# Cross-attention on one core: the first unit's keys made in the rows where they are read, and a new order of the opening

## Chip, cores and metric

One Trainium2 chip, one of its cores. The metric is device time in microseconds, the median of several executions. Everything is float32 in and out; products that need it are made from a high and a low part in TensorE's fp32r format.

## The reference, cut to what matters

Eight batches; 512 queries and 1601 keys of 256 channels each, 16 heads of 16 channels. Then the output projection, residual and layer norm.

```python
q_ = (q @ Wq + bq).reshape(b, lq, 16, 16)
k_ = (k @ Wk + bk).reshape(b, lv, 16, 16)
v_ = (v @ Wv + bv).reshape(b, lv, 16, 16)
attn = softmax(einsum('bqhd,bkhd->bhqk', q_, k_) / sqrt(16))
out = einsum('bhqk,bkhd->bqhd', attn, v_).reshape(b, lq, 256) @ Wo + bo
x = q + out
return (x - mean(x)) / sqrt(var(x) + 1e-5) * ln_g + ln_b
```

## The kernel before, in words

**Units.** A unit is one group of four heads of one batch: 32 units, unit 0 being batch 0's first group. A group is two pairs `p` of two heads `i`. Each head's channels stand in partitions 64i to 64i+49 of `keys[g]` and `qrys[g]`: 48 rows of products (keys high, high, low against queries high, low, high) and two rows of ones in the keys against two rows of shifts in the queries. The shift is the negated maximum of each query's scores. So each unit is gone through twice: first its maxima (L890, L897 on TensorE into a ring of four PSUM banks, L782 and L785 on DVE), then, for each tile of 128 keys, four scores matmuls (L970), four exponentials on ACT (L706), and four matmuls with the values (L985). The loop over the 416 tiles carries the maxima of later units (about four a tile), the next batch's projections and the last batch's ending in its gaps. It starts with LEAD = 18 maxima done beyond unit 0's 52.

**The plan.** `Plan` (L100) writes out by hand one list of items in the order in which TensorE makes them in the ring: `pq` (queries, L911), `pk` (keys of one half of the channels, four pieces of 402 or 400 columns, six matmuls each, L921), `pv` (values, seven pieces of two key tiles, twelve matmuls each, L931), `Y` and `R` (products for the maxima), `m` (the transpose of the negated maxima, the turn). An item waits until the item four places back in the ring was taken out of its bank, by ACT (kinds in `BY_ACT`) or by DVE.

**The opening.** SP loads x, the weights of queries and keys, three columns of biases, the whole context of batch 0, then the weights of values and of the output (L384 to L392). ACT and DVE split x, weights and context into high and low parts (L603 to L611, L747 to L765). TensorE makes `first`: two `pq`, four `pk` of channels 0 to 127; ACT takes each out twice, as `high` and `whole` (L621 to L632), and DVE subtracts (L762, L769). After the projection each head's 16 channels lie in one run of partitions, so DMAs place them: SP twelve for the queries (L401), ACT eight for the keys' high rows (L693), SP four for their low rows (L410). The first product waits for all of them (L887). Then SP stores keys and queries of the half to DRAM (L348, L343), from where unit 1 is loaded; batch 0's other units and all later batches go by DRAM too (`load_kq`, L355).

**The rest of it.** `second` is three `pv`, before any maximum. `ahead` is groups of 6 maxima and one item (four `pv`, then four `pk` of the other half), 70 maxima in all, with the turn of unit 0 four maxima after its last. SP's program has, in this order: unit 1's load (L419), the wait for the last `pv` to be taken (L420), the store of the values to DRAM (L421), the wait for that store, the load of unit 0's values (L423), unit 0's shifts (`place_shift`, L373, four DMAs at L380 after the wait for the turn), unit 1's values, the context of batch 1, and unit 2's load. POOL clears and sets ones in all four key buffers first (L495), then adds the bias row to the residual, splits batch 1's x, splits and stores the keys of the other half (L566 to L571) and splits batch 1's context.

`bv_wide` and `bo_row`: two small matmuls (L997) fold the value bias into the output bias; DVE adds it (L773) and clears the output bank (L775) before its first maximum.

## Time and profile before

| | us |
|---|---|
| median of 3 runs | 1335.88 |
| lowest, highest | 1331.13, 1342.49 |
| profiled execution, its own time | 1333.78 |
| its span, first to last instruction | 1332.0 |
| mean granted clock of TensorE | 0.971 |

The profiled execution's span is 1.78 us shorter than its time. In the rows, PE is TensorE's matmuls and PEld its weight loads; SPq, ACTq and POOLq are DMA issues by an engine's queue; L numbers are lines of the kernel before. A timeline row merges equal instructions that follow one another (xN) and gives in brackets the idle time before them and what ended it. In a row of a stretch, after its ends and its length, stand busy us and instructions of PE, PEld, DVE, ACT and POOL, then TensorE's granted clock (1.00 for 2.4 GHz, 0.50 for 1.2 GHz), the DMA engines' busy share and GB/s.

### The profile page before, as it was taken

What the parts mean: (1) busy time and instruction counts of PE and PEld (TensorE: products, weight loads), DVE (VectorE), ACT (ScalarE), POOL (GpSimd) and SP (SyncE); (2) the same over time, 40 slices, a digit from 0 to 9 for tenths busy, and PEclk for the clock granted to TensorE, in tenths of its full rate; (3) what the DMA queues carried; (4) which work ended last, traced back from release to release, by engine and by line L of the source; (5) the groups of instructions that cost most, each with busy time, mean ns of one, the idle gap of its engine ahead of it and who ended that gap; (6) DMA issues with size and microseconds to landing.
All of it is one profiled execution on the core that took longest, in us unless ns stands there. A gap on an engine that the chain in (4) does not pass through costs nothing.

```text
span 1332.0 us, 22565 instructions
## 1 busy us (share of the span) xinstructions
PE 1269.7 (95%) x8500; PEld 597.1 (45%) x8500; DVE 1093.9 (82%) x1975; ACT 978.9 (73%) x1908; POOL 404.2 (30%) x334
## 2 busy tenths in 40 slices
PE   5779999999999999999999999999999999999996
PEld 4444454444544445444544454444544445443323
DVE  4668888898888988898788988889888987899913
ACT  4107888778788777777787787877878777887874
POOL 4225010815044330725017240534208160203000
PEclk8668999999999999999999999999999999999998
DMA  5765564733737245552828237372646317380000
GB/s 145 169 173 109 129 128 118 146 103 85 144 100 153 95 98 151 99 113 83 148 96 167 102 75 154 93 143 98 116 130 121 74 41 141 105 155 17 18 1 16
DMA packets 50109, 144.83 MB, mean 109 GB/s; under 512 B 14448, under 2 KB 17008, under 8 KB 50000
## 3 DMA queue, kind: packets, MB, share of 16 engines
q1 hardware_dynamic: 34912, 102.30, 34.5%
q0 software_dynamic: 14832, 40.27, 12.0%
q10 hardware_dynamic: 256, 0.82, 0.4%
q8 instruction: 67, 1.10, 0.4%
q14 instruction: 42, 0.34, 0.1%
HBM read 87.83 MB, written 53.35 MB: 106 GB/s over the span
## 4 chain that ended last, share of the span: by engine, by line
PE 81%; DVE 11%; ACT 3%; DMA 2%; SPq 1%; issue 1%; POOL 0%; DVEq 0%; POOLq 0%
PE psum L985 27%; PE psum L970 26%; DVE mx L782 9%; PE psum L890 9%; PE psum L931 6%; PE psum L921 6%; PE psum L897 2%; ACT probs L706 2%; PE psum L911 2%; PE psum L938 1%; DMA ctx_in<-in_ctxT 1%; PE psum L951 1%; DMA qrys<-negT 1%; SPq L401 1%; PE psum L945 1%
## 5 line engine op out<-in xcount | busy, mean ns | idle before, releaser
L782 DVE TENSOR_REDUCE mx<-psum 128x1 f32<-128x512 f32 x1536 | 973.1, 684 | 149.9 <-PE psum L890 149.1
L706 ACT ACTIVATE probs<-psum 128x512 f32<-128x512 f32 (+1 forms) x1664 | 875.8, 599 | 225.6 <-PE psum L970 205.7
L970 PE MATMUL psum<-qrys,keys 50*128 50x512 f32 (+1 forms) x1664 | 574.8, 440 | 16.0 <-ACT probs L706 9.3
L890 PE MATMUL psum<-keys,qrys 48*128 48x512 f32 x1536 | 545.3, 447 | 11.5 <-DMA keys<-whole 9.9
L970 PEld LDWEIGHTS psum<-qrys,keys 50*128 50x128 f32 (+1 forms) x1664 | 264.0, 182 | 456.0 <-ACT probs L706 414.3
L985 PE MATMUL psum<-probs,vals 128*17 128x512 f32 (+1 forms) x3328 | 439.8, 600 | 0.7 <-ACT probs L706 0.7
L890 PEld LDWEIGHTS psum<-keys,qrys 48*128 48x128 f32 x1536 | 248.0, 189 | 34.5 <-DVE mx L782 15.0
L516 POOL TENSOR_TENSOR high<-whole,zero 128x1604 fp32r<-128x1604 f32 (+1 forms) x21 | 53.2, 2536 | 477.8 <-ACT whole L662 457.5
L985 PEld LDWEIGHTS psum<-probs,vals 128*17 128x17 f32 (+1 forms) x3328 | 55.2, 95 | 129.6 <-issue 115.0
L546 POOL TENSOR_TENSOR rstd<-mv,eps 128x1 f32<-128x1 f32 x32 | 6.1, 189 | 304.0 <-DVE mv L831 304.0
L921 PE MATMUL psum<-ctxT,wparts 128*128 128x402 f32 (+1 forms) x384 | 91.9, 379 | 4.4 <-DVE ctxT L754 4.3
L931 PE MATMUL psum<-wparts,ctxT 128*128 128x256 f32 (+1 forms) x624 | 88.9, 291 | 4.0 <-DVE negT L813 3.7
L931 PEld LDWEIGHTS psum<-wparts,ctxT 128*128 128x128 f32 (+1 forms) x624 | 77.3, 187 | 20.3 <-DVE mx L782 12.0
L921 PEld LDWEIGHTS psum<-ctxT,wparts 128*128 128x128 f32 x384 | 70.7, 200 | 27.1 <-DVE mx L782 14.5
L674 ACT ACTIVATE v_stage<-psum 128x256 f32<-128x256 f32 (+1 forms) x104 | 34.5, 383 | 54.5 <-PE psum L931 47.0
L785 DVE TENSOR_REDUCE mx<-psum 128x4 f32<-128x260 f32 x128 | 51.4, 424 | 20.6 <-PE psum L897 19.1
L519 POOL TENSOR_TENSOR whole<-whole,high 128x1604 fp32r<-128x1604 f32 (+1 forms) x21 | 67.5, 3216 | 1.6
L897 PE MATMUL psum<-keys,qrys 48*128 48x66 f32 x512 | 64.6, 269 | 0.4
L897 PEld LDWEIGHTS psum<-keys,qrys 48*128 48x128 f32 x512 | 60.7, 191 | 5.8 <-DVE mx L782 3.7
L512 POOL TENSOR_TENSOR ctxT<-ctx_in,ctxT 128x3208 fp32r<-128x3208 f32 x7 | 49.5, 7078 | 0.5
L800 DVE RECIPROCAL rden<-psum 128x16 f32<-128x16 f32 x32 | 8.0, 249 | 46.2 <-PE psum L938 46.0
L508 POOL TENSOR_TENSOR ctxT<-ctx_in,zero 128x3208 fp32r<-128x3208 f32 x7 | 38.7, 5526 | 21.0 <-DMA ctx_in<-in_ctxT 21.0
(75 smaller groups left out, 549.2 us busy)
## 6 DMA issues: line engine op xcount, KB each, us to landing
keys<-kparts SPq DMA_DIRECT2D x62, 401.0 KB, 8.7
vunits<-v_stage SPq DMA_DIRECT2D x8, 1768.0 KB, 6.1
vals<-vunits SPq DMA_DIRECT2D x32, 442.0 KB, 5.0
ctx_in<-in_ctxT SPq DMA_DIRECT2D x8, 1604.0 KB, 7.5
keys<-kparts SPq DMA_DIRECT2D x62, 200.5 KB, 7.1
kparts<-high POOLq DMA_DIRECT2D x14, 802.0 KB, 8.1
kparts<-whole POOLq DMA_DIRECT2D x14, 802.0 KB, 10.1
qrys<-qparts SPq DMA_DIRECT2D x62, 128.0 KB, 8.9
```

The source lines that it names most:

```text
L512: pool.tensor_tensor(ctxT[LO][:, :, :], ctx_in[:, :, :], ctxT[HI][:, :, :].bitcast(F32), ALU.subtract).then_inc(ctx_split, 1)
L516: pool.tensor_tensor(high[:, 0:width], whole[:, 0:width], zero[:, 0:1].to_broadcast([P, width]), ALU.add).then_inc(made_high, 1)
L519: pool.tensor_tensor(whole[:, 0:width].bitcast(F32R), whole[:, 0:width], high_f32[:, 0:width], ALU.subtract).then_inc(made, 1)
L706: act.activation(probs[0:rows, s % PBUFS, h * BANK:(h + 1) * BANK], s_bank[n % SBANKS][0:rows, :], ACT.Exp, scale=SCALE).then_inc(probs_re ...
L782: dve.tensor_reduce(mx[u % 2][:, i, p, t, c:c + 1], bank, AX.X, ALU.max).then_inc(dve_took, 1)
L785: dve.tensor_reduce(mx[u % 2][:, i, p, :, WIDE], bank[:, 0:QTILES * EVEN].rearrange("p (t k) -> p t k", t=QTILES)[:, :, 0:REST], AX.X, ALU ...
L890: mm = pe.matmul(bank, qrys[g][rows, p, t * P:(t + 1) * P], keys[g][rows, p, c * BANK:(c + 1) * BANK], start=True, stop=True)
L897: mm = pe.matmul(bank[:, t * EVEN:(t + 1) * EVEN], qrys[g][rows, p, t * P:(t + 1) * P], keys[g][rows, p, WIDE * BANK:WIDE * BANK + EVEN], ...
L921: mm = pe.matmul(bank[:, 0:KWIDE[j]], wparts[pw][:, 1, k, m * P:(m + 1) * P], ctxT[px][:, k, cols], start=(k_mm == 0), stop=(k_mm == len(t ...
L931: mm = pe.matmul(bank[0:w, i * DIM:(i + 1) * DIM], ctxT[pc][:, k, kt * P:kt * P + w], wparts[pw][:, 2, k, :], start=(k_mm == 0), stop=(k_m ...
L970: pe.matmul(s_bank[n % SBANKS][0:w, :], keys[g][rows, p, kt * P:kt * P + w], qrys[g][rows, p, :], start=True, stop=True).then_inc(scores_r ...
L985: mm = pe.matmul(o_bank[32 * h:32 * h + VW, :], vals[g][0:w, kt, h, :], probs[0:w, s % PBUFS, h * BANK:(h + 1) * BANK], start=(kt == 0), s ...
```

## The change

- Two new kinds of items. `fk` and `gk` project the keys of the first unit's first and second pair with weights whose columns hold each head's 16 columns four times (`wk_rows`, made by two copies on ACT and two on DVE, in the room of `keys[3]`). The bank then has every head's channels in all the rows where they are read. `fk` stands in `first` in place of the four `pk`; ACT writes `keys[0][:, 0]` straight from the bank, DVE writes the low rows from bank and high part. `gk` stands in `ahead`; ACT writes `keys[0][:, 1]` and a whole copy, POOL subtracts.
- The twelve DMAs that place keys are gone. The `pk` of the first half, still wanted for storing, go into `ahead`, and POOL makes their low part instead of DVE.
- `ahead` is now 2 maxima before each of four `pk` and four `gk`, then 4 maxima before each of four `pk` of the other half and seven `pv`, and the last ten maxima. `second` is gone.
- Batch 0's context is loaded in two parts by ACT's queue at its start, in place of one by SP's. A small load of the biases in the new row order (`bk_rows`, 128 x 2) is added.
- SP places the first pair's queries high parts first, without waiting for the low part; the queries are stored before the keys. Two DMAs copy rows of ones from `keys[1]`.
- POOL sets ones in buffers 1 and 2 at the start and in 3 after the store of the other half's keys; residual and split of batch 1's x come after that.
- The host lays out the new bias input. SP's program from unit 1's load on is the same.

The diff, cut to its core (indentation cut too; unchanged lines, the new semaphores and the host's lines left out):

```diff
@@ -44,6 +44,7 @@
+CTX_PARTS = [slice(0, KFIRST[2]), slice(KFIRST[2], KP)]
@@ -74,11 +75,12 @@
-BY_ACT = ("pq", "pk", "pv", "n")
...
-FIRST_VALUES, FIRST_MAXIMA = 3, 6
+BY_ACT = ("pq", "pk", "gk", "pv", "n")
...
+SOON, MAXIMA_SOON, MAXIMA_LATER = 2 * KPIECES, 2, 4
@@ -109,17 +111,15 @@
-self.first = self.add([("pq", 0, m) for m in range(HALVES)] + [("pk", 0, 0, j) for j in range(KPIECES)])
-later = [("pv", 0, j) for j in range(VPIECES)] + [("pk", 0, 1, j) for j in range(KPIECES)]
-self.second = self.add(later[:FIRST_VALUES])
-later = later[FIRST_VALUES:]
-self.ahead = range(len(self.items), len(self.items))
-for n in range(0, len(period(0)) + LEAD, FIRST_MAXIMA):
-    self.take_maxima(min(FIRST_MAXIMA, len(period(0)) + LEAD - n))
-    self.add(later[:1])
-    later = later[1:]
-assert not later
-self.ahead = range(self.ahead.start, len(self.items))
+self.first = self.add([("pq", 0, m) for m in range(HALVES)] + [("fk", 0, j) for j in range(KPIECES)])
+later = ([("pk", 0, 0, j) for j in range(KPIECES)] + [("gk", 0, j) for j in range(KPIECES)]
+         + [("pk", 0, 1, j) for j in range(KPIECES)] + [("pv", 0, j) for j in range(VPIECES)])
+start = len(self.items)
+for n, it in enumerate(later):
+    self.take_maxima(MAXIMA_SOON if n < SOON else MAXIMA_LATER)
+    self.add([it])
+self.take_maxima(len(period(0)) + LEAD - self.taken)
+self.ahead = range(start, len(self.items))
@@ -234,6 +235,10 @@
+pair_whole = flat[:, 2048:2048 + KP]
+last_keys = keys[GROUPS - 1][:, :, :].rearrange("p a k -> p (a k)")
+wk_rows = [over(last_keys, part * HALVES * PAIRS * P, HALVES, PAIRS, P) for part in (HI, LO)]
@@ -384,38 +396,42 @@
-with nc.allow_non_contiguous_dma("three columns of biases"):
+with nc.allow_non_contiguous_dma("columns of biases"):
...
-load_ctx(0)
+    sp.dma_start(bk_rows[:, :], bk_rows_in).then_inc(rows_bias_loaded, 16)
...
-sp.wait_ge(first_q_high, HALVES)
-sp.wait_ge(first_q_low, 1)
...
-    for i in range(2):
-        src = slice((PAIRS * p + i) * HD, (PAIRS * p + i + 1) * HD)
-        for part, to in FIRST_RUNS_Q:
+    for part, to in FIRST_RUNS_Q:
+        if part == HI:
+            sp.wait_ge(first_q_high, 1)
+        else:
+            sp.wait_ge(first_q_low, 1)
+        for i in range(2):
+            src = slice((PAIRS * p + i) * HD, (PAIRS * p + i + 1) * HD)
...
-                         ).then_inc(first_low_placed, 16)
+                         ).then_inc(first_q_placed[p], 16)
+sp.wait_ge(first_q_high, HALVES)
+store_first_q()
...
-sp.wait_ge(keys_ones[0], 1)
-for p in range(PAIRS):
-    for i in range(2):
-        src = slice((PAIRS * p + i) * HD, (PAIRS * p + i + 1) * HD)
-        rows = slice(TILE * i + 2 * HD, TILE * i + 3 * HD)
-        sp.dma_start(keys[0][rows, p, :].bitcast(F32), whole[src, :]).then_inc(first_low_placed, 16)
...
-store_first_q()
...
+sp.wait_ge(dve_took, took(plan.at["fk", 0, KPIECES - 1]))
+sp.wait_ge(pair_low, 2 * KPIECES)
+sp.wait_ge(keys_ones[1], 1)
+for i in range(2):
+    rows = slice(TILE * i + PROD, TILE * i + ROWS)
+    sp.dma_start(keys[0][rows, :, :].bitcast(F32), keys[1][rows, :, :].bitcast(F32)
+                 ).then_inc(first_ones_placed, 16)
...
-sp.wait_ge(keys_ones[1], 1)
@@ -558,10 +574,23 @@
-pool.wait_ge(bias_made, 1)
-residual(0)
-pool.wait_ge(act_took, took(plan.at["pq", 0, HALVES - 1]))
-split_x(1)
+for j in range(KPIECES):
+    cols = slice(KFIRST[j], KFIRST[j] + KWIDE[j])
+    pool.wait_ge(act_took, took(plan.at["pk", 0, 0, j]))
+    pool.tensor_tensor(whole[:, cols].bitcast(F32R), whole[:, cols], high_f32[:, cols], ALU.subtract
+                       ).then_inc(first_k_low, 1)
+for j in range(KPIECES):
+    cols = slice(KFIRST[j], KFIRST[j] + KWIDE[j])
+    pool.wait_ge(act_took, took(plan.at["gk", 0, j]))
+    for i in range(2):
+        rows = slice(TILE * i + 2 * HD, TILE * (i + 1))
+        if j or i:
+            pool.wait_ge(pair_low, 2 * j + i)
+        else:
+            pool.wait_ge(first_k_low, KPIECES)
+        pool.tensor_tensor(keys[0][rows, 1, cols], pair_whole[rows, cols],
+                           keys[0][rows, 1, cols].bitcast(F32), ALU.subtract).then_inc(pair_low, 1)
+pool.wait_ge(pair_low, 2 * KPIECES)
@@ -569,6 +598,10 @@
+pool.memset(keys[GROUPS - 1][:, :, :].bitcast(F32), 1.0).then_inc(keys_ones[GROUPS - 1], 1)
+pool.wait_ge(bias_made, 1)
+residual(0)
+split_x(1)
@@ -599,37 +632,54 @@
+for n in range(2):
+    cols = CTX_PARTS[n]
+    act.dma_start(ctx_in[:, :, cols], ctxT_in[0].rearrange("(h p) k -> p h k", p=P)[:, :, cols]
+                  ).then_inc(first_ctx_loaded[n], 16)
...
-act.wait_ge(ctx_loaded, 16)
-for j in range(0, KPIECES, 2):
-    cols = slice(KFIRST[j], KFIRST[j] + 2 * KWIDE[j])
+act.wait_ge(weights_hi, 1)
+for h in range(HALVES):
+    act.activation(wk_rows[HI][:, h, :, :].rearrange("p a (i r d) -> p (a i) r d", i=2, r=4),
+                   wparts[HI][:, 1, h, 0:GROUP * HD].bitcast(F32).rearrange("p (a d) -> p a d", d=HD)
+                   .unsqueeze(2).to_broadcast([P, GROUP, 4, HD]), ACT.Copy).then_inc(rows_hi, 1)
+for n in range(2):
+    cols = CTX_PARTS[n]
+    act.wait_ge(first_ctx_loaded[n], 16)
...
-act.wait_ge(wv_loaded, 16)
-act.activation(wparts[HI][:, 2, :, :], w_in[:, 2], ACT.Copy).then_inc(weights_hi, 1)
...
+act.wait_ge(rows_bias_loaded, 16)
...
-    m = it[2]
+    bank = bank_of(n)
...
+        m = it[2]
...
-        act.activation(q_high0[:, cols].bitcast(F32R), bank_of(n), ACT.Identity, bias=bq_col[:, m:m + 1]
+        act.activation(q_high0[:, cols].bitcast(F32R), bank, ACT.Identity, bias=bq_col[:, m:m + 1]
...
-        act.activation(q_whole0[:, cols], bank_of(n), ACT.Identity, bias=bq_col[:, m:m + 1]
+        act.activation(q_whole0[:, cols], bank, ACT.Identity, bias=bq_col[:, m:m + 1]
+                       ).then_inc(act_took, 1)
+        return
+    j = it[-1]
+    cols = slice(KFIRST[j], KFIRST[j] + KWIDE[j])
+    if it[0] == "fk":
+        act.activation(keys[0][:, 0, cols], bank[:, 0:KWIDE[j]], ACT.Identity, bias=bk_rows[:, 0:1]
+                       ).then_inc(first_k_made, 1)
+    elif it[0] == "gk":
+        act.activation(keys[0][:, 1, cols], bank[:, 0:KWIDE[j]], ACT.Identity, bias=bk_rows[:, 1:2]
+                       ).then_inc(pair_high, 1)
+        act.activation(pair_whole[:, cols], bank[:, 0:KWIDE[j]], ACT.Identity, bias=bk_rows[:, 1:2]
...
-        j = it[3]
-        cols = slice(KFIRST[j], KFIRST[j] + KWIDE[j])
-        if j == 0:
-            act.wait_ge(first_lo, 3)
-        act.activation(high[:, cols], bank_of(n)[:, 0:KWIDE[j]], ACT.Identity, bias=bk_col[:, m:m + 1]
+        m = it[2]
+        act.activation(high[:, cols], bank[:, 0:KWIDE[j]], ACT.Identity, bias=bk_col[:, m:m + 1]
...
-        act.activation(whole[:, cols], bank_of(n)[:, 0:KWIDE[j]], ACT.Identity, bias=bk_col[:, m:m + 1]
+        act.activation(whole[:, cols], bank[:, 0:KWIDE[j]], ACT.Identity, bias=bk_col[:, m:m + 1]
@@ -683,16 +733,13 @@
-act.wait_ge(first_k_high, KPIECES)
-act.wait_ge(keys_ones[0], 1)
-for p in range(PAIRS):
-    for i in range(2):
-        src = slice((PAIRS * p + i) * HD, (PAIRS * p + i + 1) * HD)
-        for to in (0, HD):
-            rows = slice(TILE * i + to, TILE * i + to + HD)
-            act.dma_start(keys[0][rows, p, :].bitcast(F32), high_f32[src, :]).then_inc(first_high_placed, 16)
-for n in list(plan.second) + list(plan.ahead):
-    if plan.items[n][0] in BY_ACT:
+act.wait_ge(wv_loaded, 16)
+act.activation(wparts[HI][:, 2, :, :], w_in[:, 2], ACT.Copy).then_inc(weights_hi, 1)
+for n in plan.ahead:
+    it = plan.items[n]
+    if it[0] == "gk" or it[:3] == ("pk", 0, 0):
+        take_first(n)
+    elif it[0] in BY_ACT:
@@ -748,26 +795,35 @@
-for j in range(0, KPIECES, 2):
-    cols = slice(KFIRST[j], KFIRST[j] + 2 * KWIDE[j])
-    dve.wait_ge(first_hi, 2 + j // 2)
-    made = dve.tensor_tensor(ctxT[LO][:, :, cols], ctx_in[:, :, cols],
-                             ctxT[HI][:, :, cols].bitcast(F32), ALU.subtract)
-    made.then_inc(first_lo, 1)
-dve.wait_ge(first_lo, 3)
+dve.wait_ge(weights_lo, 1)
+for h in range(HALVES):
+    dve.tensor_copy(wk_rows[LO][:, h, :, :].rearrange("p a (i r d) -> p (a i) r d", i=2, r=4),
+                    wparts[LO][:, 1, h, 0:GROUP * HD].bitcast(F32).rearrange("p (a d) -> p a d", d=HD)
+                    .unsqueeze(2).to_broadcast([P, GROUP, 4, HD])).then_inc(rows_lo, 1)
...
-dve.wait_ge(bv_spread, 1)
+for n in range(2):
+    cols = CTX_PARTS[n]
+    dve.wait_ge(first_hi, 2 + n)
+    dve.tensor_tensor(ctxT[LO][:, :, cols], ctx_in[:, :, cols], ctxT[HI][:, :, cols].bitcast(F32),
+                      ALU.subtract).then_inc(first_lo, 1)
...
+dve.wait_ge(rows_bias_loaded, 16)
+for j in range(KPIECES):
+    n = plan.at["fk", 0, j]
+    cols = slice(KFIRST[j], KFIRST[j] + KWIDE[j])
+    dve.wait_ge(item_made, n + 1)
+    dve.wait_ge(first_k_made, j + 1)
+    for i in range(2):
+        rows = slice(TILE * i + 2 * HD, TILE * (i + 1))
+        made = dve.scalar_tensor_tensor(
+            out=keys[0][rows, 0, cols], in0=bank_of(n)[rows, 0:KWIDE[j]], scalar=bk_rows[rows, 0:1],
+            in1=keys[0][rows, 0, cols].bitcast(F32), op0=ALU.add, op1=ALU.subtract)
+    made.then_inc(dve_took, 1)
...
-for j in range(KPIECES):
-    cols = slice(KFIRST[j], KFIRST[j] + KWIDE[j])
-    dve.wait_ge(act_took, took(plan.at["pk", 0, 0, j]))
-    dve.tensor_tensor(whole[:, cols].bitcast(F32R), whole[:, cols], high_f32[:, cols], ALU.subtract
-                      ).then_inc(first_k_low, 1)
@@ -880,11 +936,15 @@
-if it[1:] == (0, 0, 0, 0, 0):
-    pe.wait_ge(first_high_placed, 16 * FIRST_DMAS_HI)
-    pe.wait_ge(first_low_placed, 16 * FIRST_DMAS_LO)
+if u == 0:
...
+    if (t, c, i) == (0, 0, 0):
+        pe.wait_ge(first_q_placed[p], 16 * FIRST_DMAS_Q)
+    if p == 0 and t == 0 and i == 0:
+        pe.wait_ge(dve_took, took(plan.at["fk", 0, min(c + 1, KPIECES - 1)]))
+    elif (t, c, i) == (0, 0, 0):
+        pe.wait_ge(pair_low, 2 * KPIECES)
@@ -915,11 +975,21 @@
-        pe.wait_ge(first_lo, 2 + j // 2)
+        pe.wait_ge(first_lo, 3)
...
+elif it[0] in ("fk", "gk"):
+    j = it[2]
+    p = 0 if it[0] == "fk" else 1
+    pe.wait_ge(rows_hi, HALVES)
+    pe.wait_ge(rows_lo, HALVES)
+    pe.wait_ge(first_lo, 2 + j // 2)
+    cols = slice(KFIRST[j], KFIRST[j] + KWIDE[j])
+    for k_mm, (k, (pw, px)) in enumerate(terms):
+        mm = pe.matmul(bank[:, 0:KWIDE[j]], wk_rows[pw][:, k, p, :], ctxT[px][:, k, cols],
+                       start=(k_mm == 0), stop=(k_mm == len(terms) - 1))
@@ -996,9 +1066,10 @@
-for n in list(plan.second) + list(plan.ahead):
+for n in plan.ahead:
...
+pe.wait_ge(first_ones_placed, 16 * 2)
```

## Rows read from the trace of the kernel before

**Rows 1.** The page: busy time, share of the span and instructions of each engine.
```profile
PE 1269.7 (95%) x8500; PEld 597.1 (45%) x8500; DVE 1093.9 (82%) x1975; ACT 978.9 (73%) x1908; POOL 404.2 (30%) x334
```

**Rows 2.** The chain of waits, 0 to 110 us: start, length (us), what.
```profile
3.79 11.46 DMA ctx_in<-in_ctxT
...
34.59 5.94 DMA keys<-whole
...
85.84 10.20 DMA qrys<-negT
...
96.17 0.80 PE psum L970 x2
```

**Rows 3.** The timeline, 0 to 45 us: start, length, engine, line, operation.
```profile
7.23 1.06 ACT L605 ACTIVATE wparts<-probs 128x1024 fp32r<-128x1024 f32 x1 [1.80 <-DMA probs<-in_L_xattn_Wk]
...
9.69 4.76 PE L911 MATMUL psum<-xT,wparts 128*128 128x512 f32 x12 [9.69 <-DVE wparts L749]
...
18.67 0.67 ACT L621 ACTIVATE o_out<-psum,bq_col 128x512 fp32r<-128x512 f32 x1
...
21.18 1.23 DVE L762 TENSOR_TENSOR o_out<-o_out 128x1024 fp32r<-128x1024 f32 x1 [0.43 <-ACT o_out L623]
...
22.32 0.68 DVE L764 TENSOR_TENSOR wparts<-probs,wparts 128x512 fp32r<-128x512 f32 x1
22.50 9.31 SPq L401 DMA_DIRECT2D qrys<-o_out  x12
22.93 0.57 DVE L769 TENSOR_TENSOR whole<-whole,high 128x402 fp32r<-128x402 f32 x1
...
27.30 0.42 DVE L773 TENSOR_TENSOR bo_row<-psum,bo_row 128x256 f32<-128x256 f32 x1
27.90 0.48 DVE L775 MEMSET psum<- 128x512 f32 x1 [0.18 <-DVE bo_row L773]
...
41.47 3.68 DVE L782 TENSOR_REDUCE mx<-psum 128x1 f32<-128x512 f32 x6 [13.09 <-PE psum L890]
```

**Rows 4.** The timeline, 45 to 110 us.
```profile
49.16 1.67 PE L931 MATMUL psum<-wparts,ctxT 128*128 128x256 f32 x12
...
53.23 1.67 PE L931 MATMUL psum<-wparts,ctxT 128*128 128x256 f32 x12
...
66.15 2.38 PE L921 MATMUL psum<-ctxT,wparts 128*128 128x402 f32 x6
...
68.46 2.96 PE L890 MATMUL psum<-keys,qrys 48*128 48x512 f32 x6
...
76.42 1.36 PE L921 MATMUL psum<-ctxT,wparts 128*128 128x400 f32 x6
...
77.71 0.49 PE L890 MATMUL psum<-keys,qrys 48*128 48x512 f32 x2
...
81.43 3.58 POOL L569 TENSOR_TENSOR probs<-probs 128x1604 fp32r<-128x1604 f32 x1
...
83.72 2.74 SPq L380 DMA_DIRECT2D qrys<-negT  x4
```

**Rows 5.** Busy time by stretch (us; x instructions), granted clock, DMA share, GB/s.
```profile
11.00:12.00 1.00, 1.00 (x4) 0.71 (x4) 0.00 (x0) 0.00 (x0) 1.00 (x2) 1.00 1.03 430
...
49.00:51.00 2.00, 1.90 (x15) 1.71 (x15) 1.90 (x4) 0.13 (x1) 0.00 (x0) 1.00 0.76 262
65.00:68.00 3.00, 3.00 (x8) 2.22 (x8) 2.77 (x5) 0.00 (x0) 0.00 (x0) 0.50 1.01 183
```

**Rows 6.** DMA issues of 0 to 110 us: KB each, median us to landing.
```profile
vunits<-v_stage SPq DMA_DIRECT2D x1, 1768.0 KB, 13.0
...
qrys<-o_out SPq DMA_DIRECT2D x12, 32.0 KB, 2.0
```

**Rows 7.** DMA issues of the whole span.
```profile
vunits<-v_stage SPq DMA_DIRECT2D x8, 1768.0 KB, 6.1
vals<-vunits SPq DMA_DIRECT2D x32, 442.0 KB, 5.0
```

26 lines of the change are left out of this document (18 added, 8 removed).

## The prediction

> **What bounds the kernel now.** I read the busy shares first. TensorE is busy 95% of the span [rows 1]; in the long loop over the 416 key tiles it is the bound, and the change touches nothing there. What is left is the opening. The chain of waits in order of time tells it apart: the context's load is waited for until 15.25, the placing of the first unit's keys until 40.5, and the row of shifts until 96.03; the first scores matmul starts at 96.17 [rows 2]. So everything before 96.17 is what the change can alter, and its worth is the difference in that one moment; from there to the end lie 1235.8 us which I leave as they are. The timeline of 0 to 45 us shows the two halves of the opening's cost: SP needs 9.31 us to issue 12 small placing DMAs, and DVE takes its first maximum at 41.47 [rows 3]. From 41.47 on DVE is what paces: six maxima are 3.68 us [rows 3], and a group of six with a projection of values starts every 4.07 us (49.16, 53.23), so 0.4 us a group beside the maxima [rows 4]. With keys projected at the low clock, TensorE paces instead: 2.38 for the piece and 2.96 for six score products [rows 4].
>
> **The end of the opening: a queue.** SP places the shifts (four issues, 2.74 us from 83.72 [rows 4]) only after it has stored the values, waited for that store and loaded the first unit's. Now the values are projected first, so that store is long done and the shifts wait for the maxima alone. After the change the values are the last of 19 items: the last piece comes after maximum 60, while the shifts' turn comes after maximum 56. The SP program between them is not changed. The store, 13.0 us here beside unit 1's load and 6.1 in the median [rows 6, 7], moves onto the path. This is the part that speaks against the change, and it is in the sum.
>
> **Part by part, the front.** (1) Context leaves SP's queue, where it stood behind three loads of biases and ended at 15.25 [rows 2], and goes in two halves at the head of ACT's. It now runs beside x and the weights. The weights landed at 7.23 and the first matmul began at 9.69, 2.46 later (ACT 1.06, DVE 1.23) [rows 3]. Half of the context is 0.8 MB, 1.9 us at the 430 GB/s of the stretch 11 to 12 [rows 5]. Bounds for the weights' delay: 0 and 3.8 us (all of the context ahead of them). I take 1.3: the first half alone (1.9) can be in the way before the weights, and some of it goes while x is split: weights at 8.5, first matmul at 11.0. The Trainium skill, "DMA: Bandwidth & Descriptors", section "Queues, rings and completion order", says that the DMA engines serve their queues in turn, so another queue gives no bandwidth of its own. No row here has the two loads side by side; without sharing the sum would be 1.3 us less.
> (2) Queries: 12 matmuls, 4.76 [rows 3]: to 15.7. The split of context needs two ACT and two DVE operations, done before 16 if the context lands by 12. The two copies of key weights on ACT and on DVE (256 elements each, not in the trace; bounds 0.2 and 0.7 each by the 512-element forms of 0.6 to 0.7) lie beside the query matmuls. Cost nothing; without that cover 0.8.
> (3) ACT takes the second half of the queries in two operations (0.67 each [rows 3]) to 17.1, DVE subtracts (1.23 [rows 3]) to 18.3. TensorE meanwhile makes the four pieces of keys.
> (4) Gone: eight DMAs from ACT and four from SP that place keys, and with them their landing until 40.5 [rows 2]. In their place ACT writes each piece over all rows (4 x 0.6, beside) and DVE makes the low part by eight operations of 32 partitions from PSUM. That form is not in the trace; nearest is 0.57 for 402 columns [rows 3]; bounds 0.42 (256 columns from PSUM [rows 3]) and 0.69. I take 0.57: 4.6, to 22.9.
> (5) DVE still has the low part of the value weights 0.68, the bias row 0.42 and the clearing of a bank 0.48 [rows 3], some 1.8 with gaps: first maximum at 24.7. Queries for the first pair need four high DMAs (issued from 15) and two low after 18.3, some 0.6 us an issue by 9.31/12 with its later ones slower [rows 3]: 19.6, and 2.0 to land [rows 6]: 21.6. So DVE is later than they are, and the first maximum moves from 41.47 to 24.7, 16.8 us.
>
> **The middle, which grows.** Before, from 41.47 on: eleven pieces (three of them before it) and 70 maxima. After: 4 pieces for storing, 4 for the second pair, 4 of the second half and 7 of values, 19 in all. At the full clock a key piece is 1.36 and two score products 0.49 [rows 4]:
> - groups of 2 maxima and a key piece: 1.36 + 0.49 + 0.1 = 1.95; at half clock 2.38 + 0.98 = 3.36 (two of the six in 2.96 [rows 4]). I take 2.2, one in six at half: 8 x 2.2 = 17.6. DVE has only 1.23 of maxima in it; TensorE paces.
> - groups of 4 maxima and a key piece of the second half: DVE 4 x 0.613 + 0.1 = 2.55: 10.2 for four. At half clock 2.38 + 4 x 0.49 = 4.3.
> - groups of 4 maxima and values: 2.45 + 0.4 = 2.86 by the rows of 4.07: 20.0 for seven. At half clock up to 3.3 + 2.0.
> - the turn of the shifts, DVE some 0.75.
> Sum 48.6: last values at 73.3, taken by ACT 73.7. ACT's two operations on each of the eight pieces (1.2 us) fit in 1.95. POOL subtracts for the stored keys 4 x 0.9 and for the second pair 8 x 0.9 (3.58 for 1604 columns [rows 4]) = 10.8; it is done about when group 8 ends or 2 us later, and the second pair's products begin with maximum 27, after group 10, 6 us on. Cost nothing; uncovered from a POOL time 1.5 times as long. The ones placed by SP and unit 1's load, issued about 43 to 51, land some 10 us before maximum 53.
>
> **The end.** Store of values 6.1 [rows 7] (bounds 4 and 13): 79.8. Load issue 0.4, four shifts 2.74: 82.9. Landing: 10.2 in the chain [rows 2], beside two stores of 802 KB by POOL that are now over by 70; bounds 2.0 [rows 6] and 10.2; the load of values ahead of them takes 5.0 [rows 7] from 2.7 earlier; I take 2.6: 85.5. First scores at 85.7 in place of 96.17: 10.5 us gained. Beyond it nothing is late: the maxima after the last piece (10 x 0.61) end at 80. The ends of the next stage (x split, unit 2's keys) move earlier with it or have more than 10 us.
> The profiled execution took 1333.78 (span 1332.0 and 1.78 around it), 2.1 below the median shown. 1333.8 - 10.5 = **1323.3**.
>
> **The clock.** Granted clock 1.00 (2.4 GHz) in 49 to 51, 0.50 (1.2 GHz) in 65 to 68, and TensorE is busy nearly throughout in both [rows 5]. It rose again by the piece of 1.36 at 76.42 [rows 4]. The Trainium skill, "TensorE: Matmul & The Clock Gate", section "Part 1: The HAM clock gate", says that the throttled state is the default and sustained activity releases it. The stretch 65 to 68 is busy and yet at half; the rule alone would put all 19 groups at full, 2 us below my sum. That row, taken for all, gives the second rival.
>
> **Rivals.**
> 1. Forecast, 1323; own range 1317 to 1329. Chance 0.50.
> 2. Slower: the middle runs at 1.2 GHz. For: before, the key groups did until 74, one of three shown [rows 4, 5]. Against: the value groups did not, and the new groups hold more projection between score products. All at half: 26.9 + 17.4 + 7 x 4.9 = 78.6, 30 more than my 48.6: scores at 116, 1353. It loses the gain from about seven groups at half on; a likely partial case is 1342. Chance 0.13.
> 3. The queue at the end: store 13 and shifts 10.2 as in before [rows 2, 6]. 73.7 + 13 + 3.1 + 10.2 = 100, 1337.6; one of the two alone 1330. For: they are rows. Against: the transfers beside them are gone from that time. Chance 0.14.
> 4. The front does not shorten so far: weights late by all of the context (3.8) and DVE's eight operations at 0.69: 3.5 us more, 1327 to 1329. Chance 0.13.
> 5. Full clock throughout, no sharing, shifts landing in 2.0: 2 + 1.3 + 0.6 less, 1319. Chance 0.10.
>
> **From these.** The chances fall thus against the median of 1335.9, of which about 1% (13 us) can be told from no change: cases 1 and 5 lie at the edge of it. Faster by over 1% 0.30, within 0.59, slower 0.11. Range 1315 to 1339: below it little; above it most of rival 2.
>
> **What would show it.** First maximum near 25, with DVE and not a DMA before it; groups of 1.95 at clock 1.0; last values near 74; in the chain a new DMA piece, the store of values, of about 6 us, then the shifts' landing of under 4; first scores near 86; the rest 1236 us long. Wrong if the first maximum is later than 29, if PEclk shows halves between 25 and 75, or if the loop after the first scores is not the same length.

## Result and profile after

Over twenty executions of each, the changed kernel took 1330.01 us in the median (1320.59 to 1344.22), the kernel before 1336.35 (1329.50 to 1348.79). The ratio is 0.9941, with a 95% interval of 0.9915 to 0.9967: 7.9 us less (4.4 to 11.4), forecast 10.5. A ratio leaves out executions more than 1.5% above the fastest of the same kernel, here the longest of the twenty; the two medians alone differ by 6.3. The time lies in the range; the gain is clear of the noise and under 1%.

The profiled execution is the longest of the twenty, 1344.22 us with a span of 1342.4, and that has to be read first. Its chain of waits (start, length, what) answers to [rows 2]:

```profile
1.75 11.77 DMA probs<-in_L_xattn_Wk
...
16.00 5.16 PE psum L971 x12
...
32.21 2.31 PE psum L981 x6
...
79.59 5.94 DMA vunits<-v_stage
...
88.01 1.76 DMA qrys<-negT
...
89.91 0.80 PE psum L1040 x2
```

The first scores start at 89.91, in place of 96.17: 6.3 us earlier, though the span is 10.4 longer. The timeline of the opening (start, length, engine, line, operation), against [rows 3] and [rows 4]:

```profile
13.54 1.06 ACT L642 ACTIVATE wparts<-probs 128x1024 fp32r<-128x1024 f32 x1 [5.84 <-DMA probs<-in_L_xattn_Wk]
...
23.74 5.24 DVE L820 SCALAR_TENSOR_TENSOR keys<-psum,bk_rows,keys 32x402 fp32r<-32x402 f32 x8
...
30.74 2.41 DVE L838 TENSOR_REDUCE mx<-psum 128x1 f32<-128x512 f32 x4
...
35.18 2.37 PE L981 MATMUL psum<-ctxT,wparts 128*128 128x400 f32 x6
```

The weights landed at 13.5 and not at 7.2; the first maximum is at 30.74 in place of 41.47. The eight operations that make low rows of keys are 0.65 each. A group with a key piece is 3.0 us long at the low clock (2.37 for the piece). Further on:

```profile
44.89 7.94 POOL L591 TENSOR_TENSOR keys<-probs,keys 32x402 fp32r<-32x402 f32 x7
...
49.30 1.36 PE L981 MATMUL psum<-ctxT,wparts 128*128 128x402 f32 x6
...
62.38 1.67 PE L1001 MATMUL psum<-wparts,ctxT 128*128 128x256 f32 x12
...
65.26 1.67 PE L1001 MATMUL psum<-wparts,ctxT 128*128 128x256 f32 x12
...
79.59 0.38 SPq L364 DMA_DIRECT2D vunits<-v_stage  x1
```

At these places the clock is full: 1.36 for a key piece, and the groups of values start every 2.88 us (62.38, 65.26). The store of the values is issued at 79.59, and the chain goes on through it.

The span is 10.4 us longer although the first scores came 6.3 us earlier, so 16.7 us were lost behind them. Busy time by stretch tells where (columns as in [rows 5]: the number behind the POOL column is the granted clock):

```profile
35.00:40.00 5.00, 5.00 (x15) 3.90 (x14) 2.58 (x4) 1.72 (x4) 2.08 (x2) 0.50 0.15 57
130.00:135.00 5.00, 5.00 (x27) 2.33 (x29) 3.75 (x7) 4.04 (x9) 0.00 (x0) 0.50 1.12 188
...
1275.00:1280.00 5.00, 5.00 (x21) 1.03 (x20) 0.00 (x0) 2.95 (x6) 0.00 (x0) 0.50 0.00 0
```

TensorE is busy in all of each stretch and runs at 1.2 GHz. The first of the three is in the opening. Half clock at 130 to 150 and, with a break, at 1270 to 1305 is in the loop, whose program the change does not touch; the trace of before has none at 130 to 150 and some at 1270 to 1275 only. The piece at 130 begins behind a pause: TensorE stood still for 2.27 us until 129.10, waiting for unit 1's shifts, which landed 6.79 us after their last issue. Unit 0's output is taken from its bank at 132.05, against 138.17 before; from there to the end 1210.4 us are left, against 1193.8.

```profile
129.10 0.47 PE L1040 MATMUL psum<-qrys,keys 50*128 50x512 f32 x1 [2.27 <-DMA qrys<-negT]
...
132.05 0.60 ACT L770 ACTIVATE o_out<-psum 128x512 f32<-128x512 f32 x1 [0.86 <-PE psum L1055]
```

### The profile page after: what moved, and what is told of

Same layout as the page of the kernel before. It is cut to its first block, busy times and chain, and to the rows that moved or that the text cites. A ratio compares the mean times of both kernels' runs of the same rounds, so it can differ in the third digit from the quotient of the medians.

```text
span 1342.4 us, 22705 instructions
## 1 busy us (share of the span) xinstructions
PE 1282.8 (96%) x8548; PEld 601.0 (45%) x8548; DVE 1097.5 (82%) x1981; ACT 987.0 (74%) x1922; POOL 413.9 (31%) x345
## 4 chain that ended last, share of the span: by engine, by line
PE 85%; DVE 9%; ACT 2%; DMA 2%; issue 1%; SPq 0%; POOL 0%; DVEq 0%; POOLq 0%
PE psum L1055 28%; PE psum L1040 26%; PE psum L950 9%; DVE mx L838 7%; PE psum L981 6%; PE psum L1001 6%; PE psum L957 2%; PE psum L971 2%; ACT probs L753 2%; PE psum L1008 1%; PE psum L1021 1%; DMA probs<-in_L_xattn_Wk 1%; DMA qrys<-negT 1%; PE psum L1015 1%; PE psum L962 0%
## 5 line engine op out<-in xcount | busy, mean ns | idle before, releaser
L1040 PEld LDWEIGHTS psum<-qrys,keys 50*128 50x128 f32 (+1 forms) x1664 | 266.8, 185 | 467.0 <-ACT probs L753 413.4
L1055 PE MATMUL psum<-probs,vals 128*17 128x512 f32 (+1 forms) x3328 | 448.6, 612 | 0.7 <-ACT probs L753 0.7
L950 PEld LDWEIGHTS psum<-keys,qrys 48*128 48x128 f32 x1536 | 244.4, 187 | 23.1 <-DVE mx L838 9.8
L981 PEld LDWEIGHTS psum<-ctxT,wparts 128*128 128x128 f32 x384 | 68.9, 196 | 24.5 <-DVE mx L838 14.7
L957 PEld LDWEIGHTS psum<-keys,qrys 48*128 48x128 f32 x512 | 60.8, 189 | 5.6 <-DVE mx L838 3.6
L971 PE MATMUL psum<-xT,wparts 128*128 128x512 f32 x96 | 29.6, 451 | 16.0 <-DVE wparts L796 16.0
```

The source lines that it names most:

```text
L950: mm = pe.matmul(bank, qrys[g][rows, p, t * P:(t + 1) * P], keys[g][rows, p, c * BANK:(c + 1) * BANK], start=True, stop=True)
L957: mm = pe.matmul(bank[:, t * EVEN:(t + 1) * EVEN], qrys[g][rows, p, t * P:(t + 1) * P], keys[g][rows, p, WIDE * BANK:WIDE * BANK + EVEN], ...
L971: mm = pe.matmul(bank, wparts[pw][:, 0, k, m * P:(m + 1) * P], xT[px][:, k, :], start=(k_mm == 0), stop=(k_mm == len(terms) - 1))
L981: mm = pe.matmul(bank[:, 0:KWIDE[j]], wparts[pw][:, 1, k, m * P:(m + 1) * P], ctxT[px][:, k, cols], start=(k_mm == 0), stop=(k_mm == len(t ...
L1040: pe.matmul(s_bank[n % SBANKS][0:w, :], keys[g][rows, p, kt * P:kt * P + w], qrys[g][rows, p, :], start=True, stop=True).then_inc(scores_r ...
L1055: mm = pe.matmul(o_bank[32 * h:32 * h + VW, :], vals[g][0:w, kt, h, :], probs[0:w, s % PBUFS, h * BANK:(h + 1) * BANK], start=(kt == 0), s ...
```

## Experiments

Each was run beside the kernel before, on the same chip. The median of before was 1345.24 in the first series, 1335.04 in the second and 1337.65 in the third, so medians of different series are not set against each other; ratios and the moments inside the traces are.

**The changed kernel once more.** No edit.

> The changed kernel once more, for a second trace. Theory (the opening is fixed, the loop's granted clock is not): first maximum at 30.7 and first scores at 89.9 within 0.5 us of the trace shown, while the stretch from the first scores to the end, 1252.5 us there, comes out different, between 1230 and 1250, with fewer half-clock stretches in the loop. Rival (the change itself made the loop longer): the stretch from the first scores to the end is 1250 or more again, and half clock stands at the same places (130 to 150, 1270 to 1305).

```profile
1.75 11.20 DMA probs<-in_L_xattn_Wk
...
77.19 5.94 DMA vunits<-v_stage
...
85.61 1.76 DMA qrys<-negT
```

```profile
29.86 2.41 DVE L838 TENSOR_REDUCE mx<-psum 128x1 f32<-128x512 f32 x4
...
126.10 0.60 ACT L770 ACTIVATE o_out<-psum 128x512 f32<-128x512 f32 x1
```

The weights landed 0.6 us earlier and the first maximum came at 29.86, 0.9 earlier; two of the first eight groups ran at half clock in place of three; the first scores came at 87.50 (the lines end at 85.61 + 1.76). That is 2.4 us from the first trace, more than the half microsecond expected; the opening is not as fixed as the theory had it, and differences of 2 us between single traces have to be read with that in mind. The stretch from the first scores to the end is 1232.7 us (before 1235.8, first trace 1252.5), and from unit 0's output 1194.1 (before 1193.8). The half clock at 130 to 150 and at 1270 to 1305 is gone, and with it the pause in front of 130; some 4 us of half clock stand at 1255 to 1265. The rival falls: this trace has the loop no longer than before. Ratio 0.9867 (0.9798 to 0.9937), 1321.98 to 1338.97.

The twenty executions say the same without a trace: 1320.59 us went with a mean granted clock of 0.990, 1325.15 with 0.986, 1330.94 with 0.982, 1335.82 with 0.974, 1340.21 with 0.973. The line through all twenty loses 1.05 us for each 0.001 of clock (correlation -0.97). So nearly all of the spread of some 20 us goes with the clock.

**Context after the weights.**

```diff
-for n in range(2):
-    cols = CTX_PARTS[n]
-    act.dma_start(ctx_in[:, :, cols], ctxT_in[0].rearrange("(h p) k -> p h k", p=P)[:, :, cols]
-                  ).then_inc(first_ctx_loaded[n], 16)
 act.wait_ge(x_loaded, 16)
...
 act.wait_ge(weights_loaded, 16 * 2)
+for n in range(2):
+    cols = CTX_PARTS[n]
+    act.dma_start(ctx_in[:, :, cols], ctxT_in[0].rearrange("(h p) k -> p h k", p=P)[:, :, cols]
+                  ).then_inc(first_ctx_loaded[n], 16)
```

> ACT issues the two loads of the context only after the weights have landed. Theory (the context beside the weights held them up, 13.5 in place of 7.2): weights at 7.2 to 7.6, first matmul at 10.7 to 11.2 (16.0 before), first maximum at 25.5 to 27, first scores 4 to 5 us before 89.9. Rival (the extra small loads and the row loads by POOL held the weights up, not the context): weights still after 11, first scores within 1.5 us of 89.9. Second rival (the context becomes what is late): weights at 7.3 but the context's low parts only after 18, first maximum at 28 or later, first scores 1.5 to 2.5 us earlier.

```profile
7.75 0.94 ACTq L640 DMA_DIRECT2D ctx_in<-in_ctxT  x2
8.74 1.06 ACT L642 ACTIVATE wparts<-probs 128x1024 fp32r<-128x1024 f32 x1 [3.19 <-issue]
...
11.20 5.46 PE L971 MATMUL psum<-xT,wparts 128*128 128x512 f32 x12 [11.20 <-DVE wparts L796]
...
13.81 1.55 ACT L651 ACTIVATE ctxT<-ctx_in 128x1608 fp32r<-128x1608 f32 x1 [3.26 <-DMA ctx_in<-in_ctxT]
...
27.97 2.41 DVE L838 TENSOR_REDUCE mx<-psum 128x1 f32<-128x512 f32 x4
```

The weights are there at 7.75 and the first matmul starts at 11.20: it was the context that held them up, for 5.2 to 5.8 us, and the first rival falls. But the first half of the context comes at 13.8, DVE's low parts follow from 15.4 to 19.2, and the first maximum is at 27.97, 1.9 before the second trace, where the second rival had it. The first scores come at 85.20. That is 4.7 before the 89.9 which the expectation names, as the theory had it, but only 2.3 before the second trace, so about half of it can be scatter of the opening. The theory is right on the cause, the second rival on what becomes late in its place. Ratio 0.9892 (0.9819 to 0.9965), not to be told from the changed kernel's.

**The kernel before with this part alone.**

```diff
 @block.scalar
+for cols in (slice(0, KFIRST[2]), slice(KFIRST[2], KP)):
+    act.dma_start(ctx_in[:, :, cols], ctxT_in[0].rearrange("(h p) k -> p h k", p=P)[:, :, cols]
+                  ).then_inc(first_ctx_loaded, 16)
...
-act.wait_ge(ctx_loaded, 16)
+act.wait_ge(first_ctx_loaded, 16 * 2)
...
-load_ctx(0)
```

> The kernel before, with only the context loaded in two parts at the head of ACT's queue. Theory (this part of the change, by itself, delays the weights by six microseconds and brings the context less than two earlier): weights at 13 to 13.6 (7.2 before), first matmul at 15.5 to 16.1 (9.7), first key piece at 20.1 to 21.3 (18.7), first maximum 1.5 to 2.5 us later than 41.47. Rival (out of the queue of the bias loads the context comes by 11 and the front gains): first key piece before 18.7 and first maximum before 41.4.

Timeline, and in third place one line of the chain of waits:

```profile
13.26 1.06 ACT L608 ACTIVATE wparts<-probs 128x1024 fp32r<-128x1024 f32 x1 [5.63 <-DMA probs<-in_L_xattn_Wk]
...
20.18 4.55 PE L924 MATMUL psum<-ctxT,wparts 128*128 128x402 f32 x24
...
35.01 3.11 DMA keys<-whole
...
39.06 3.68 DVE L785 TENSOR_REDUCE mx<-psum 128x1 f32<-128x512 f32 x6 [11.61 <-PE psum L893]
```

The weights are late by the same 6.0 us and the first key piece by 1.4, as the theory had it. The four pieces take 4.55 in place of 6.91: TensorE goes into them straight from the queries, and the granted clock is 1.00 from 15 to 25 where before has 0.69 and 0.62. So they end 0.9 earlier than before. The first maximum is 2.4 us earlier and not later: the theory has the wrong sign, and the rival the right one without its reason, for the first key piece is not early. The wait that ends last in front of the maximum is another, the landing of SP's placing of keys. It was issued 0.4 later than before (35.01, 34.59) and landed in 3.11 us in place of 5.94 [rows 2], and that is the gain. The last of ACT's eight placings was issued by 32.3 in place of 34.2; whether that made the landing short is not shown. The gain was gone again by the first scores, at 96.50 against 96.17, behind much the same landing of the shifts (9.84 us). One execution: 1328.90.

**Context by SP, behind the weights.**

```diff
 for n, w in enumerate((Wq, Wk)):
     sp.dma_start(w_in[:, n], w.rearrange("(h p) n -> p h n", p=P)).then_inc(weights_loaded, 16)
+for n in range(2):
+    cols = CTX_PARTS[n]
+    sp.dma_start(ctx_in[:, :, cols], ctxT_in[0].rearrange("(h p) k -> p h k", p=P)[:, :, cols]
+                  ).then_inc(first_ctx_loaded[n], 16)
 with nc.allow_non_contiguous_dma("columns of biases"):
```

The two loads are taken out of ACT's head, and DVE's copy of the value bias goes behind its low parts of the context.

> The changed kernel with the two context loads in SP's queue, behind the weights and ahead of the biases. Theory (DMA engines serve ACT's and SP's loads side by side; in one queue weights come first and the 4 us of bias loads last): weights at 7.2 to 7.6, context whole at 11 to 12, biases at 14.5 to 16, first matmul at 9.7 to 10, first maximum at 25.5 to 27 (29.9 and 30.7 before), first scores 3 to 4.5 us before the 87.5 of the second trace. Rival (the biases now come last and hold the taking of the queries): first queries taken after 17.5, first maximum at 28 or later, gain under 2.

```profile
9.86 1.06 ACT L642 ACTIVATE wparts<-probs 128x1024 fp32r<-128x1024 f32 x1 [4.32 <-DMA probs<-in_L_xattn_Wk]
...
12.22 1.55 ACT L651 ACTIVATE ctxT<-ctx_in 128x1608 fp32r<-128x1608 f32 x1 [0.56 <-DMA ctx_in<-in_ctxT]
...
14.36 1.55 ACT L651 ACTIVATE ctxT<-ctx_in 128x1600 fp32r<-128x1600 f32 x1 [0.59 <-DMA ctx_in<-in_ctxT]
...
26.71 2.41 DVE L838 TENSOR_REDUCE mx<-psum 128x1 f32<-128x512 f32 x4
```

Weights at 9.83, later than the 7.2 to 7.6 expected; the halves of the context at 12.2 and 14.3, where 11 to 12 was expected for the whole; first maximum at 26.71, 3.2 before the second trace, first scores 84.34, also 3.2. The theory holds in its order of landing and its size at the end, not in its moments. Loads issued behind the weights in the same queue still cost them something: 9.83 here against 7.75 where the context was issued only after they had landed, and 9.4, 8.3 and 8.3 in the three later runs that keep this edit. By what mechanism is open. Ratio 0.9908 (0.9876 to 0.9940).

**DVE's three operations later.**

```diff
-dve.tensor_tensor(wparts[LO][:, 2, :, :], w_in[:, 2], wparts[HI][:, 2, :, :].bitcast(F32), ALU.subtract
...
-dve.tensor_tensor(bo_row[:, :], o_bank[:, 0:DIM], bo_row[:, :], ALU.add).then_inc(bias_made, 1)
...
-dve.memset(o_bank, 0.0).then_inc(bank_cleared, 1)
...
 for i in range(len(order) + NORM_LAG):
+    if i == 8:
+        dve.tensor_tensor(wparts[LO][:, 2, :, :], w_in[:, 2], wparts[HI][:, 2, :, :].bitcast(F32), ALU.subtract
...
+        dve.tensor_tensor(bo_row[:, :], o_bank[:, 0:DIM], bo_row[:, :], ALU.add).then_inc(bias_made, 1)
...
+        dve.memset(o_bank, 0.0).then_inc(bank_cleared, 1)
```

> DVE makes the low part of the value weights, the bias row and the cleared bank after its eighth item instead of before its first maximum. Theory (the three operations, 1.7 us with their gaps, stand between the keys' low rows and the first maximum, while TensorE paces the groups that follow): first maximum 1.7 us earlier (28.2 to 29.0), first scores 1.5 to 2 us earlier, and 3 to 4.5 if the shorter pause of TensorE before it also keeps the full clock. Rival (the first maximum is held by the products): under 0.7 us earlier everywhere.

```profile
29.21 2.48 DVE L830 TENSOR_REDUCE mx<-psum 128x1 f32<-128x512 f32 x4
...
30.56 1.37 PE L982 MATMUL psum<-ctxT,wparts 128*128 128x402 f32 x6
...
32.28 1.36 PE L982 MATMUL psum<-ctxT,wparts 128*128 128x400 f32 x6
```

The weights landed at 13.4 here, 0.5 later than in the second trace, and still the first maximum is at 29.21, 0.65 earlier; counted from the weights it is 1.1 earlier. Behind it the key pieces take 1.36 from the first on, and the granted clock is 1.00 from there to 75, where the two traces of the changed kernel have 0.50 until 36 or 41. First scores at 85.68, 1.8 earlier than in the second trace. The theory's 1.7 at the first maximum was too much, its gain at the first scores right. Ratio 0.9878 (0.9828 to 0.9928), and the four times are close together: 1317.65 to 1319.63.

**Three maxima in place of four.**

```diff
-SOON, MAXIMA_SOON, MAXIMA_LATER = 2 * KPIECES, 2, 4
+SOON, MAXIMA_SOON, MAXIMA_LATER = 2 * KPIECES, 2, 3
```

> Three maxima in place of four before each of the last eleven pieces, 21 in place of 10 after them. Theory (the last values, their store of 5.9 us and what SP has behind it stand on the path, and the maxima after them lie beside it): each of the eleven groups 0.4 to 0.5 us shorter, last values taken at 74.5 to 76 (79.6 before), store seen at 80.5 to 82, first scores at 85 to 86.5, 3.5 to 5 earlier. Rival (DVE's maxima are the bound and the store only lies beside them): DVE ends its 70 maxima later than 88 and the first scores come within 1 us of 89.9.

SP's part of the timeline:

```profile
73.30 0.38 SPq L364 DMA_DIRECT2D vunits<-v_stage  x1
84.02 0.34 SPq L382 DMA_DIRECT2D vals<-vunits  x1
84.40 2.70 SPq L392 DMA_DIRECT2D qrys<-negT  x4
```

The values were ready at 73.30, 6.3 before the first trace, whose front this run shares (first maximum at 30.73). But the store took until 84.0, 10.7 us in place of 5.9. POOL's two stores of keys (issued at 64.34, 10.7 to land) and the residual's load (waited for until 79.5) were still under way; in the first trace that load was in when the store was issued, at 79.59. First scores at 88.38: 1.5 earlier, not 3.5 to 5. The theory is right on where the path goes and wrong on the price of a store begun early. Ratio 0.9872 (0.9804 to 0.9939).

**Shifts before the store.**

```diff
+place_shift(0)
 store_v(0)
 sp.wait_ge(v_written, 16)
 load_v(0, 0)
-place_shift(0)
```

> SP places unit 0's shifts before it stores the values. Theory (two things end in the same queue: shifts for the scores, and stored values for the first product with values): first scores at 83 to 85, after the last of the ahead items, but the first matmul with values waits for the load until 90 to 93, so that the loop starts two tiles early and then stands; what is left is a gain of 0 to 2 us at the 20th tile. Rival (only the shifts were late): scores 6 us earlier and the products with values too, the whole 6 us kept.

```profile
77.28 2.70 SPq L392 DMA_DIRECT2D qrys<-negT  x4
...
80.02 0.44 SPq L364 DMA_DIRECT2D vunits<-v_stage  x1
...
81.24 1.00 PE L1040 MATMUL psum<-qrys,keys 50*128 50x512 f32 x2
...
84.50 2.90 PE L971 MATMUL psum<-xT,wparts 128*128 128x512 f32 x6 [2.07 <-POOL xT L519]
...
89.60 1.05 PE L1055 MATMUL psum<-probs,vals 128*17 128x512 f32 x8
```

The scores start at 81.24, 6.3 before the second trace. Then TensorE waits: batch 1's queries (2.90 at half clock) stand in the gap, and their x is split by POOL only until 84.4; the first product with values comes at 89.60, against 93.57 in the second trace. Unit 0's output is taken at 122.12, 4.0 earlier. More is left than the theory gave, two thirds of the rival's 6. One execution: 1319.03.

**Values before the other half's keys.** The order of the kernel before, in the new stage.

```diff
-+ [("pk", 0, 1, j) for j in range(KPIECES)] + [("pv", 0, j) for j in range(VPIECES)])
++ [("pv", 0, j) for j in range(VPIECES)] + [("pk", 0, 1, j) for j in range(KPIECES)])
```

> The seven value pieces before the four pieces of the other half's keys, as in the kernel before, the rest of the change kept. Theory (the store of the values then lies beside the maxima, and the keys' store, which the first exponential waits for, takes its place): shifts placed by 78 to 80 and first scores at 80 to 83, but the first exponential only at 92 to 95, since POOL's two passes (6.5 us) and a store of 10 follow the last key piece at about 77; net 2 to 5 us longer in the opening than the changed kernel. Rival (the keys' store is hidden): first exponential within 1 us of the first scores, 5 us gained.

POOL's part of the timeline:

```profile
82.56 2.86 POOL L595 TENSOR_TENSOR probs<-probs,zero 128x1604 fp32r<-128x1604 f32 x1 [32.57 <-ACT probs L712]
...
89.37 1.28 POOL L549 DMA_DIRECT2D kparts<-probs  x2 [0.30 <-POOL probs L598]
...
105.82 1.88 POOL L516 TENSOR_TENSOR xT<-x_in,zero 128x1024 fp32r<-128x1024 f32 x1
```

The first exponential is at 101.66 and the first product with values at 115.49, 22 us later than in the second trace. The keys' last piece is taken at 82.4, POOL needs 6.5 us for it, stores, and then has the residual, whose load it waits for until 103, in front of batch 1's x: split only from 105.82, and TensorE waits 22.6 us for it. One execution: 1352.21. Expected were 2 to 5 us; the price was four times that and more, since POOL's program hangs on the same piece. Against that, values placed last cost a store of 5.9 us on the path.

**The two edits of the front together.** The two loads as above and, of DVE's three operations:

```diff
-dve.tensor_tensor(wparts[LO][:, 2, :, :], w_in[:, 2], wparts[HI][:, 2, :, :].bitcast(F32), ALU.subtract
...
+    if i == 8:
+        dve.tensor_tensor(wparts[LO][:, 2, :, :], w_in[:, 2], wparts[HI][:, 2, :, :].bitcast(F32), ALU.subtract
```

> The two edits of the front together: context by SP behind the weights, and DVE's three operations after its eighth item. Theory (they act at different places and add up): first maximum at 24.5 to 25.5, full clock from there to 70, first scores at 81 to 83 (87.5 and 89.9 for the changed kernel), a stretch of 1230 to 1236 after them where the clock holds. Rival (the weights landed at 9.8 and not at 7.2 in the one and the key pieces pace in the other, so that they overlap): first maximum at 26 or later, first scores at 84.

```profile
71.36 5.94 DMA vunits<-v_stage
...
79.77 1.76 DMA qrys<-negT
```

First maximum at 25.23, first scores at 81.67, unit 0's output taken at 120.45, and 1191.4 us from there to the end. They add up, and a little more: 5.8 us before the second trace at the first scores, 3.2 and 1.8 singly; the clock is at 1.00 until 70. Ratio 0.9835 (0.9813 to 0.9857), median 1314.97: faster than the kernel before. Its interval does not touch that of the changed kernel's twenty executions (0.9915 to 0.9967), but it lies inside the wide one of its four (0.9798 to 0.9937); that it is faster than the changed kernel rests on the moments in the traces more than on the times.

**With the shifts first, too.** The last kernel and this:

```diff
+place_shift(0)
 store_v(0)
...
-place_shift(0)
```

> The same with unit 0's shifts placed before the values are stored. Theory (two waits end the opening, shifts for scores and stored values for products with values, and the second is the longer by some 4 us less than now): first scores at 76 to 78, first product with values at 84 to 86 (93.6 in the second trace, 89.6 with only this edit), two tiles of scores in between. Rival (the queue order is worth nothing once the front is early, because batch 1's x is split too late): first product with values at 87 or later.

First scores at 74.40, first product with values at 82.88, but unit 0's output only at 119.53, 0.9 before the run above: TensorE is at half clock from 75 to 90, and POOL's split of x is waited for until 77.4. The theory's moments came, a little earlier than written; they brought next to nothing, since this trace was 0.9 ahead already at the first maximum (24.29, 25.23). Ratio 0.9850 (0.9808 to 0.9893), median 1318.52.

**With one group's values apart, and x split sooner.** The last kernel and this:

```diff
 place_shift(0)
-store_v(0)
-sp.wait_ge(v_written, 16)
+sp.dma_start(vunits[0, 0], v_stage[:, 0, :, :, :].rearrange("p t h w -> p (t h w)")).then_inc(first_v_written, 16)
+sp.wait_ge(first_v_written, 16)
 load_v(0, 0)
+sp.dma_start(vunits[0, 1:GROUPS].rearrange("g p n -> p g n"),
+             v_stage[:, 1:GROUPS, :, :, :].rearrange("p g t h w -> p g (t h w)")).then_inc(v_written, 16)
+sp.wait_ge(v_written, 16)
...
+split_x(1)
 pool.wait_ge(bias_made, 1)
 residual(0)
-split_x(1)
```

> The same again, with the first group's values stored and loaded by themselves ahead of the other three groups', and batch 1's x split by POOL before the residual. Theory (the first product with values needs 442 KB, not 1768): the store seen 3 us after its issue and not 6, first product with values 2.5 to 4 us before that of the run before, 81 to 83. Rival (what holds it is the projection at half clock between the first tiles): first product with values within 1 us of that run.

The store of one group is seen 2.67 us after its issue and the first product with values is at 80.64, 2.2 earlier. Unit 0's output is taken at 120.43, no earlier at all: TensorE now waits for unit 2's queries, whose load SP issues behind the values and the next context, and behind that pause, which ends at 102.77, the granted clock is 0.60 from 105 to 110. Of what was waited for between 80 and 115 (engine, line, releaser: us, times, longest):

```profile
PE psum L955 <- DMA qrys<-qparts: 2.8, 1, 2.8
```

Ratio 0.9851 (0.9823 to 0.9879), median of all six 1321.47; by neither is it faster than the two edits of the front alone. The rival falls for the first product with values, and the theory's gain is given back some 20 us later: from here on each wait that is moved out of the opening brings up the next one.

## Why the prediction came out so

The direction came out and the time lies in the range, which from 1315 to 1339 holds the median of before as well and so asked little. Of the mechanism, the middle and the end held in their terms; the front did not, and of the forecast's own signs of being wrong all three came in the first trace: the first maximum later than 29 (30.74, and 29.86 in the second), half clock between 25 and 75 (31 to 41), and a loop of another length. In the second trace the loop's length held. By its own steps:

- *Weights at 8.5 (bounds 7.2 and 11).* Wrong, and outside its bounds: 13.5 and 13.0. This is the step that failed. I had the second half of the context behind the weights; both halves went beside them, and Wk came no sooner than the last of the context. Even the upper bound, all of the context ahead of the weights, was too low, since it went by the 430 GB/s of one short stretch; 5 to 10 of the first trace has 306 GB/s, by which 1604 KB are 5.4 us and not 3.8 (an estimate). Three DMA issues (KB, us to landing) and that stretch:

```profile
ctx_in<-in_ctxT ACTq DMA_DIRECT2D x1, 804.0 KB, 7.8
...
ctx_in<-in_ctxT ACTq DMA_DIRECT2D x1, 800.0 KB, 11.5
...
probs<-in_L_xattn_Wk SPq DMA_DIRECT2D x1, 256.0 KB, 11.8
...
5.00:10.00 5.00, 0.00 (x0) 0.00 (x0) 1.37 (x2) 1.06 (x1) 4.10 (x2) 1.00 1.03 306
```

The Trainium skill, "DMA: Bandwidth & Descriptors", section "Queues, rings and completion order", has the DMA engines serve their queues in turn; the trace agrees that a second queue takes from the first, 11.8 us to landing in place of 5.5. It does not show equal turns: x and both weights, 1024 KB of SP's queue, came in no sooner than ACT's 1604 KB. With the load moved out of the way the weights were back at 7.75. First matmul at 16.0 and not 11.0: 5.0 us of the gain gone, of which the two experiments on it gave back 2.3 and 3.2, because the context is then the later one.
- *Eight operations of DVE, 4.6 us.* 5.24 (0.65 each, bound 0.69). Right within its bounds. With the queries at 5.15 in place of 4.76 and gaps, from first matmul to first maximum 14.7 us, worked out 13.7.
- *Three operations of 1.8 us in front of the first maximum.* Right (29.02 to 30.82); what they did beside that, a pause of TensorE and two or three groups at half clock after it, was not in the sum except by the 2.2 a group.
- *The middle, 48.6 us and 0.4 for ACT.* 48.85 from the first maximum to the store's issue, in the first trace. Right: eight groups of 2.1 in the mean (worked out 2.2), value groups of 2.88 (2.86). POOL needed 1.04 and 1.13 an operation, not 0.9, and hid it as said.
- *The end: 6.1, 3.1, 2.6.* 5.94, 2.5 to the last shift's issue, 1.76 to its landing and 0.14: 10.3 us in place of 12.0. Rival 3 falls for this kernel; the 10.7 us of the run with three maxima shows how near it was, since there the store was issued 6.3 us sooner.
- *Rest of the loop as before.* 1235.8 before; 1232.7 in the second trace. In the first, 1252.5, with half clock at places where the second has none. That the change has no part in it is shown by the second trace only; what made unit 1's shifts late in the first is open.

So at the first scores the gain is 6.3 and 8.7 us in the two traces, forecast 10.5; the timed 7.9 lies between. That is in part luck: the spans of the same two traces are 10.4 us longer and 11.8 shorter than that of before. Split at the first maximum, the forecast was 16.8 us gained up to it and 6.3 given back behind it; the traces have 10.7 and 11.6 gained, 4.5 and 2.9 given back. The forecast was too high by the weights (5.0) and the front (1.0), and too low by the end (1.7) and, in the second trace, by unit 0, whose output came 12.1 us earlier: before, the loop's first tiles ran at half clock until 109, after it until 91 (96 in the first trace).

One thing the sum left out altogether. Added up over stretches of 1 us, the first 130 us hold 65 us of half clock in the trace of before, 24 and 21 in the two of the changed kernel, and 14 with both edits of the front (pauses of TensorE at half clock are counted in). Before, TensorE stood idle from 30.8 to 40.7 for the placing of the keys and went on at half clock. So part of what the change gains is the clock behind the pause that it removed, and not the pause. How much is not separated: no run here makes the keys in their rows without the new order of the opening.

Rival 2, half clock in all of the middle, did not come: two or three of 19 groups. (Its sum takes 4.9 us for a group of values at half clock, where the middle has 3.3 + 2.0; by that it is 1356 and not 1353.) The Trainium skill, "TensorE: Matmul & The Clock Gate", section "Part 1: The HAM clock gate", has sustained activity release the throttle. The traces show both sides: the run with DVE's operations later has 1.00 from 29 to 75, while 35 to 40 of the first trace is busy for all of 5 us and at 0.50.

## To carry over

A load that is moved to another queue to have it sooner takes its time from what was first in the old one: look which of the two is needed first, and price the others' delay at the whole of its bytes, and at the rate of a stretch in which several loads run (306 GB/s here, not 430). Even that was low here: 5.4 us, against 5.8 and 6.3 measured. Where a stage ends in a queue of ordered waits, putting an item last puts everything behind it in that queue on the path; a store begun earlier gains little while other transfers are under way (1.5 of 6.3 us here). And where a kernel's times scatter with the granted clock, judge a change of one per cent by moments inside the traces up to a common event, of which two traces of one kernel can differ by 2.4 us, and only then by the total.
